# Eight cores, three layers of attention and experts: value products in runs, layer 0 in natural tile order, and a new order of work

**Trace summary.** One profiled execution on the slowest core, in us unless ns is written; L12 is line 12 of the kernel. 1 busy time (PEld: TensorE's weight loads), 2 busy tenths in 40 slices (PEclk: granted clock), 3 DMA queues, 4 the chain that ended last, 5 costly groups with the idle time before them and its releaser, 6 DMA issues.

```text
span 575.7 us, 11945 instructions; the slowest of 8 cores (569.4 to 575.7 us)
## 1 busy us (share of the span) xinstructions
PE 489.0 (85%) x4808; PEld 238.0 (41%) x4808; DVE 406.1 (71%) x748; ACT 370.4 (64%) x513; POOL 140.2 (24%) x381
## 2 busy tenths in 40 slices
PE   3667989999898999988787888989899987998965
PEld 2544357346433733552122222342234444564544
DVE  4227895976878687687679879886895738578114
ACT  2415468688677676468565676659778793756832
POOL 6235331351233033203010100040311253312110
PEclk9557899999999999699989989998899998899979
DMA  8964710022050003303200000000700033000000
GB/s 148 247 137 113 126 18 2 1 65 50 2 112 3 1 3 66 82 2 83 29 1 2 3 2 0 3 3 2 159 10 2 19 69 71 15 2 13 3 1 9
DMA packets 37232, 24.21 MB, mean 42 GB/s; under 512 B 5832, under 2 KB 35768, under 8 KB 37048
## 3 DMA queue, kind: packets, MB, share of 16 engines
q1 hardware_dynamic: 37176, 23.44, 19.7%
HBM read 14.10 MB, written 8.91 MB: 40 GB/s over the span
## 4 chain that ended last, share of the span: by engine, by line
PE 54%; DVE 21%; ACT 12%; issue 5%; POOL 3%; DMA 3%; SPq 1%; POOLq 0%; DVEq 0%; ACTq 0%
PE PS L914 16%; DVE NM L1168 15%; PE PS L893 9%; ACT EXPS L1045 8%; PE PS L1015 8%; PE PS L865 8%; PE PS L840 4%; PE PS L1024 3%; DMA scratch_parts<-PARTS 2%; PE PS L937 1%; DVE WS L1385 1%; PE PS L957 1%; PE PS L881 1%; DMA KS<-scratch_parts 1%; DVE WD L1381 1%
## 5 line engine op out<-in xcount | busy, mean ns | idle before, releaser
L1168 DVE TENSOR_REDUCE NM<-PS 128x2 f32<-128x1024 f32 (+1 forms) x248 | 293.2, 1215 | 60.5 <-PE PS L872 31.2
L1045 ACT ACTIVATE EXPS<-PS 128x1024 f32<-128x1024 f32 (+1 forms) x280 | 247.6, 933 | 90.6 <-PE PS L893 88.4
L914 PE MATMUL PS<-EXPS,V 128*32 128x256 f32 (+2 forms) x1984 | 161.3, 403 | 3.0 <-ACT EXPS L1045 2.0
L893 PE MATMUL PS<-QS,KS 64*128 64x256 bf16 (+2 forms) x992 | 104.0, 283 | 28.4 <-DVE NM L1168 16.1
L865 PE MATMUL PS<-KS,QS 64*128 64x512 bf16 (+1 forms) x544 | 100.9, 389 | 18.5 <-ACT EXPS L1045 5.9
L893 PEld LDWEIGHTS PS<-QS,KS 64*128 64x128 bf16 x992 | 32.5, 95 | 118.1 <-issue 38.4
L1455 POOL CAST CT<-NM 128x8 bf16<-128x8 f32 (+2 forms) x44 | 8.8, 200 | 249.4 <-DVE NM L1182 131.9
L914 PEld LDWEIGHTS PS<-EXPS,V 128*32 128x32 f32 x1984 | 41.7, 110 | 51.9 <-issue 35.5
L865 PEld LDWEIGHTS PS<-KS,QS 64*128 64x128 bf16 x544 | 26.2, 97 | 73.1 <-issue 24.4
L1015 PE MATMUL PS<-HID,W 128*128 128x256 f32 x228 | 55.5, 400 | 0.8 <-ACT HID L1133 0.7
L1015 PEld LDWEIGHTS PS<-HID,W 128*128 128x128 f32 x228 | 44.7, 201 | 8.9 <-ACT HID L1133 2.3
(11 more groups left out here) (121 smaller groups left out, 454.5 us busy)
## 6 DMA issues: line engine op xcount, KB each, us to landing
KS<-scratch_parts SPq DMA_DIRECT2D x16, 192.0 KB, 4.6
scratch_parts<-PARTS SPq DMA_DIRECT2D x15, 192.0 KB, 2.5
QS<-scratch_parts SPq DMA_DIRECT2D x14, 192.0 KB, 4.4
scratch_parts<-PARTS SPq DMA_DIRECT2D x18, 128.0 KB, 2.0
W<-weights SPq DMA_DIRECT2D x1, 2050.0 KB, 16.8
QS<-query_rows SPq DMA_DIRECT2D x6, 256.0 KB, 9.6
KS<-scratch_parts SPq DMA_DIRECT2D x4, 384.0 KB, 6.1
scratch_parts<-PARTS SPq DMA_DIRECT2D x3, 384.0 KB, 2.8
```

The lines of the kernel that those rows point to most:

```text
L893: last = pe.matmul(ring_bank(s, BANK, e)[:, i * n * P:(i + 1) * n * P], KS[at, par, 2 * g + q, kt * P:(kt + 1) * P], QS[at, par, 2 * g + q ...
L914: last = pe.matmul(to[32 * j:32 * j + 32, (lo - a0) * P:na * P], V[:, l % 2, kt, VW * h:VW * h + 32], exps(l, u, g, kt)[:, j, :], start=(k ...
L1045: act.activation(planes, both_banks(of, many * w).rearrange("p e (q n) -> p e q n", q=many), ACT.Exp)\
L1168: dve.tensor_reduce(least, both_banks(of, many * n).rearrange("p e (q n) -> p e q n", q=many), AXX, ALU.max, negate=True).then_inc(sm["v_r ...
```

**Timings so far.**

| | us |
|---|---|
| median of 3 runs | 576.8 (575.14 to 591.17) |
| the profiled execution | 577.47 |
| its span, the slowest core (core 5) | 575.7 |
| spans of the eight cores | 569.4 to 575.7 |

**Reference program.**

```python
x = x + 0.5 * ffn(layernorm(x))
x = x + attn(layernorm(x))        # 16 heads of 8, keys shared by 4, no mask
x = x + 0.5 * ffn(layernorm(x))
# ffn: h = rms(x); causal attention, 16 heads of 8, q and k rms-normed
#      x = x + ao (its first 32 columns zeroed); xf = rms(x); top 2 of 4 experts by gate
#      x + (sum of weighted experts, first 32 columns zeroed)
```

**Modification.**

- `values` steps cover a run of key tiles, up to 512 columns together (RUN_COLS; two tiles where a unit has two query tiles, up to four with one). All other steps that wait for or free by them go by runs. The bank of the sums is taken from the ring, which now has all eight banks, from the first run to `evac`.
- Layer 0 works in natural tile order: query tile a meets key tiles 0 to a, no mask rows. Its extra query rows (rows00, rows01 and the mask) are zeroed by two VectorE memsets, step `clear`, which the first `stack` of queries waits for. m_x of layer 0 writes to XT, and a GpSimd step `swap` blends the pair's tiles with 0 and 1 (SHARES, a small load) into own-first order for layer 1.
- `turn`'s copy moves from VectorE to ScalarE; m_u moves from VectorE to GpSimd; the second root of the statistics is a GpSimd step of its own, p_rstd.
- w_late is cut into w_up, w_mid, w_down and w_attn; these and layer 1's extra rows are planned behind the stack of keys of layer 0's second chunk, one behind the other. ScalarE takes the table of the root at the very start.
- The planner has other costs, models the TensorE clock and the DMA queue, has an urgency by kind and layer, RELUCTANCE 604.66 and CUT_RELUCTANCE 329.49: the order of the work is a new one.

```diff
 def token_tiles(r):
+    return list(range(T))
+def own_first(r):
     return [t for i in range(PAIRS) for t in (OWN[r][i], 4 * i + 1 - OWN[r][i])]
...
 def first_query(l, kt):
-    return (2 * (kt // 2), 0, kt // 2)[l]
+    return (kt, 0, kt // 2)[l]
...
+RUN_COLS = 512
+def value_steps(l, u, g):
+    runs = []
+    for kt, _, n in pieces(l, u):
+        if runs and runs[-1][2] + n * P <= RUN_COLS:
+            runs[-1][1:] = [kt, runs[-1][2] + n * P]
+        else:
+            runs.append([kt, kt, n * P])
+    return [("values", l, u, g, first, last) for first, last, _ in runs]
...
 def max_steps(l, u, g):
-        end = (k0 + nk) * P if not is_ffn(l) else (position(l, a) // 2 + 1) * 2 * P
+        end = ((a + 1) * P, (k0 + nk) * P, 2 * (a + 1) * P)[l]
...
+LATE = ["w_up", "w_mid", "w_down"] + [f"{k}1{e}" for k in ("keys", "rows") for e in range(2)] + ["w_attn"]
+        if name in LATE:
+            at = LATE.index(name)
+            after = [("d", ("load", LATE[at - 1]) if at else ("stack", 0, 1, 1))]
+        step(("load", name), ("d", ISSUE_US, after))
...
-RELUCTANCE = 3.0
+RELUCTANCE = 604.66
-CUT_RELUCTANCE = 1.0
+CUT_RELUCTANCE = 329.49
...
-    banks, bank, before, last, empties = list(range(SUMS, 8)), {}, {}, {}, {}
+    banks, bank, before, last, empties = list(range(8)), {}, {}, {}, {}
...
-            at = NTH_UNIT[l, u, g] % SUMS * BANK
+            at = ring[value_steps(l, u, g)[0]][0] * BANK
...
+                        run = [p for p in pieces(l, u) if first <= p[0] <= end]
+                        for kt, lo, n in run:
+                            for j in range(4):
+                                h = 4 * g + j
+                                last = pe.matmul(to[32 * j:32 * j + 32, (lo - a0) * P:na * P], V[:, l % 2, kt, VW * h:VW * h + 32],
+                                                 exps(l, u, g, kt)[:, j, :], start=(kt == kts[0]), stop=(kt == kts[-1]))
                         last.then_inc(sm["t_values"], 1)
...
+                act_waits.wait_ge("v_ones", sm, 1)
+                act.activation(ROOT[:, 0:1], CMP[:, 0, 0, 0:1], ACT.Sqrt)
...
+                        act.activation(CTS[0:rows, i % 2, 0:n], ring_bank(s).bitcast(BF16)[0:rows, 0:n], ACT.Copy).then_inc(sm["s_turn"], 1)
...
+                    elif s[0] == "clear":
+                        for e in range(2):
+                            rows = QS[HROWS * e + 32:HROWS * (e + 1), 0, :, :].rearrange("p m t -> p (m t)").bitcast(FP32)
+                            last = dve.memset(rows, 0.0)
+                        last.then_inc(sm["v_clear"], 1)
...
+                    elif s[0] == "swap":
+                        _, l, c = s
+                        lo, n = DONE[l][c]
+                        pool_waits.wait_ge("d_shares", sm, 16)
+                        pool_waits.wait_ge("v_x", sm, nth["v", ("m_x", l, c)])
+                        for place in range(2):
+                            at = 2 * (lo + place)
+                            share = SHARES[:, at:at + 2].unsqueeze(2).to_broadcast([P, 2, D])
+                            last = pool.tensor_tensor(XS[:, place, :, :], XT[:, :, :], share, ALU.mult)
+                        link(last)
+                        pool.tensor_tensor(x_tiles[:, lo:lo + n, :], XS[:, :, 0, :], XS[:, :, 1, :], ALU.add).then_inc(sm["g_swap"], 1)
```

More of the change, by code:

```diff
@@ L93, in additive_rows @@
             query[1, ALIBI_ROW + 2 * n + 1, h] = part
+    query[0, 0, 0, 0:2 * T] = np.stack([tiles % 2 == 0, tiles % 2 == 1], axis=1).reshape(-1)
     for p, tile in enumerate(tiles):
@@ L280 @@
[L280 to L318, removed]
+        ["keys00", "keys01", "shares"] + LATE
@@ L334 @@
+STRETCH_US, COOL, WARM = 3.413, 0.41, 0.76
+TRANSFER = {("load", "x0"): 0.8, ("load", "x1"): 0.8, ("load", "x2"): 1.5, ("load", "vectors"): 0.1, ("load", "heads"): 0.1, ("load", "shares"): 0.1,
+            ("load", "w_early"): 1.4, ("load", "w_up"): 2.5, ("load", "w_mid"): 2.8, ("load", "w_down"): 2.2, ("load", "w_attn"): 1.3,
+            ("load",): 1.7, ("p_store",): 0.8, ("stack",): 2.6, ("turn",): 0.3, ("rows2",): 3.4, ("m_x",): 0.5}
+LANDING_US = 1.7
 ISSUE_US = 0.62
-SIGNAL = {"t": 0.24, "s": 0.08, "v": 0.08, "g": 0.1}
+SIGNAL = {"t": 0.22, "s": 0.17, "v": 0.14, "g": 0.1}
@@ L408, in all_steps @@
                 exps = exps + [("g", ("diag", l, u, g, kt))]
-            v = ("values", l, u, g, kt)
-            ready = [("s", ("p_v", l, c)) for c in chunks_over(l, (kt, 1))]
-            free = [("s", ("evac",) + SEQ[i - SUMS])] if i >= SUMS else []
-            step(v, ("t", 0.03 + 0.43 * w / BANK, exps + ready + free + [value_chain, ("v", ("ones",))]))
+            known[kt] = exps
+        for v in value_steps(l, u, g):
+            run = range(v[4], v[5] + 1)
+            us = sum(0.03 + 0.85 * piece(l, u, kt)[2] * P / BANK for kt in run)
+            ready = [("s", ("p_v", l, c)) for c in chunks_over(l, (v[4], len(run)))]
+            step(v, ("t", us, [k for kt in run for k in known[kt]] + ready + [value_chain, ("v", ("ones",))]))
             value_chain = ("t", v)
@@ L571, in plan @@
     free_at = dict.fromkeys("tsvgd", 0.0)
[L572 to L573 removed]
+    banks, bank, before, last, empties = list(range(8)), {}, {}, {}, {}
+    running, start, now, table, cut, moving = [], {}, 0.0, "sqrt", "whole", 0.0
     for op in ops:
@@ L594, in plan @@
                 continue
-            cost = {}
-            for o in can:
-                cost[o] = 0.0
-                if e == "s" and table not in TABLES.get(table_of(o), (table,)):
-                    cost[o] = RELUCTANCE
-                elif e == "t" and CUT.get(o[1][0], "whole") != cut:
-                    cost[o] = CUT_RELUCTANCE
-            op = max(can, key=lambda o: way[o] - cost[o])
+            changes = {o: e == "s" and table not in TABLES.get(table_of(o), (table,)) or e == "t" and CUT.get(o[1][0], "whole") != cut
+                       for o in can}
+            shy = RELUCTANCE if e == "s" else CUT_RELUCTANCE
+            op = max(can, key=lambda o: way[o] - shy * changes[o])
             more = 0.0
-            if e == "s" and cost[op]:
+            if e == "s" and changes[op]:
                 more, table = TABLE_US, TABLES[table_of(op)][0]
             if e == "t":
-                more, cut = CUT_US * (cost[op] > 0), CUT.get(op[1][0], "whole")
+                more, cut = CUT_US * changes[op], CUT.get(op[1][0], "whole")
+                stream(now + more, now + more + slowdown(now) * ops[op][0])
+                more += (slowdown(now) - 1) * ops[op][0]
             ready[e].remove(op)
```

291 lines of the change are left out of this document (182 added, 109 removed).

**Outcome.** Change in run time: -2.7%.

The changed kernel takes 560.66 us (median; 559.31 to 568.9 in 4 runs), the kernel before, timed with it, 576.12. The ratio is 0.973, 95% interval 0.970 to 0.976: faster by 2.7%, where 548 against 576.8, 5%, was forecast. The profiled execution's slowest core is core 6, 557.6 us; the slowest of before spanned 575.7. Executions in which the cores of one die ran longer at a lower clock are left out of all ratios. The measured time is in the range (525 to 568), just outside the forecast's own (538 to 560), and has little over half of the forecast gain.

What follows compares the result with a forecast made beforehand. TensorE's instruction stream was taken to bound the body, VectorE second, DMA at the start. TensorE -17, VectorE -7.8, ScalarE -0.5, swap +2 and start -6 gave -29.3 on 577.5: 548 us, own range 538 to 560, wider range 525 to 568.

Steps and rivals of the forecast that it cites:

- the rival of the collision: Late loads delay stacks and turned maxima of layer 0's first units, 7.3 us twice, +15: 562 us; chance 0.07.
- The start: Beginning of the kernel: x normalised 5.3 us later, first stores 7.3 and table 1.3 saved; -6 in all, bounds 0 and -12.
- Value products in runs: TensorE's value products: 248 steps become 128, about 100 fewer shape changes at 0.25 us, 25 us less (bounds 16 to 42).
- That these fractions carry over is an assumption: Removed busy time counts at the end by 0.54 for TensorE, 0.30 for VectorE, 0.19 for ScalarE.
- The order itself: New urgencies by kind and layer across the kernel: priced at 0, with 10 us each way.
- The bank's wait at 0: Value sums take a bank from the ring of eight, so the wait for ScalarE's evacuation goes: priced at 0.
- The turned copies at no net change: 44 copies of turned maxima: 12.6 us leave VectorE, 16.9 us are added to ScalarE.
- The loads of tables: ScalarE's 36 table loads at 1.283 us fall to about 24 to 28, 10 fewer: 12.8 us.
- the +2 for it on the path: GpSimd's swap behind layer 0's four chunks, 2.2 us each: one put on the path, +2 (bounds 0 and 9).
- Nearly all the removed work comes off: Rival: TensorE's 31.9 us count at 0.9, -29, with order -6: about 530 us; chance 0.2.
- Swallowed: Rival: runs wait for two tiles of exponentials, replacing TensorE's saving; -12, 565 us; chance 0.15.
- Slower: Rival: ScalarE's reluctance to switch tables stops exponentials for whole expert chunks and starves TensorE: 590 us; chance 0.08.

Runs made afterwards that it cites:

- after_loads: Changed kernel with its eight late loads moved behind the third chunk's stack of keys and w_up's scaling ahead of m_ao: 563.87 us, ratio to before 0.9746.
- before_loads: Kernel before with w_late and layer 1's extra-row loads moved behind the third chunk's stack of keys, w_late's scaling ahead of m_ao: 592.25 us, ratio 1.0112.
- after_fill: after_start with the late loads placed by hand where the DMA engines were idle, behind several chunks' stacks of keys: 553.81 us, ratio to before 0.9576.
- after_best: after_fill with GpSimd's first-chunk squares and splits ahead of other chunks' statistics and m_u, memsets one step earlier: 554.81 us, ratio to before 0.9556.
- after_split: Changed kernel with all but the last tile of each value run one step earlier, 84 more changes of array shape: 570.03 us, ratio to before 0.9812.
- before_pairs: Kernel before with each value step moved back to directly ahead of the last of its run of up to 512 columns: 598.43 us, ratio 1.020.
- after_wide: Changed kernel with layer 0's maxima again taken over both key tiles of a pair for even query tiles: 562.03 us, ratio to before 0.9692.
- after_wait: Changed kernel with each head group's first value run again waiting for ScalarE's evacuation of the group before: 563.04 us, ratio to before 0.9735.
- before_turn: Kernel before with the 44 copies of turned maxima on ScalarE instead of VectorE, at their planned start times: 578.54 us, ratio 1.0021.
- after_start: Changed kernel with x first in SP's queue and the zero memsets behind the statistics and first normalisation: 555.46 us, ratio to before 0.9608.

**Why the prediction was right and where it was wrong.**

**Direction and range: right.** Faster by more than 2% had 0.78. That the number fell into the range is in part luck: a start that came out some 12 to 15 us worse than forecast was made up in part by 4 to 6 us more gain behind it, and the measured time is nearly that of the rival of the collision (562), which had 0.07.

**"The start", -6 us: wrong, and the largest miss.** It came out at some 6 to 9 us the other way by the marks. Three steps of it failed. The late loads were put down as falling "into 35 to 60 us", with 16.8 us as their length, and then priced at nothing in the sum; the chain shows their delay in stores (6.17) and keys (13.56), 11 us in all. That was the rival "the late loads collide", at 0.07, with 15 us. Its mechanism is right: in after_loads and before_loads the delay moves with the loads, and in after_fill, where they are spread out, the keys take 8.83 and 3.6 us of the mean span are won back. Its chance was far too low. Second, the first maxima came at 38.76 instead of near 34. Normalisation began at 12.79 against 12.6 forecast, but GpSimd's squares of the first chunk, which the estimate did not follow, waited behind roots and m_u, until 18.37:

```profile
14.33 1.02 POOL RR L1561
15.35 1.59 POOL UM L1580 x2
...
17.34 1.03 POOL RSTD L1569
18.37 1.17 POOL SQ L1590 x2
```

I had costed m_u as hidden "in good time before the attention output" and not asked what stood behind it on GpSimd. With x first, the memsets later and the squares ahead (after_best) the first maxima came at 33.14. Third, the old stores' 9.81 us were taken as pure loss; before_loads, where moving them won some 3 us for the first maxima and cost 1.1% of the whole, shows that the early loads were the cheaper evil. The price of the memsets was near: 6.9 us for the two against 8.0.

```profile
L1252 DVE MEMSET QS<- 32x4096 f32 x2 | 6.9, 3472 | 2.6 <-PEq L1744 1.7 <-issue 0.9
```

**"Value products in runs", 25 us of TensorE, -13.5 at the end: size near, premise incomplete.** The stretches of value products went from 230 to 124, so 106 changes of shape and not 100. TensorE's rows of value products, scores and maxima, before and after, tell where the busy time went:

```profile
L914 PE MATMUL PS<-EXPS,V 128*32 128x256 f32 (+2 forms) x1984 | 161.3, 403 | 3.0 <-ACT EXPS L1045 2.0
L893 PE MATMUL PS<-QS,KS 64*128 64x256 bf16 (+2 forms) x992 | 104.0, 283 | 28.4 <-DVE NM L1168 16.1
L865 PE MATMUL PS<-KS,QS 64*128 64x512 bf16 (+1 forms) x544 | 100.9, 389 | 18.5 <-ACT EXPS L1045 5.9
```

```profile
L998 PE MATMUL PS<-EXPS,V 128*32 128x256 f32 (+2 forms) x1984 | 135.2, 391 | 1.5 <-POOL EXPS L1524 1.4
L976 PE MATMUL PS<-QS,KS 64*128 64x256 bf16 (+2 forms) x992 | 105.7, 286 | 24.3 <-ACT EXPS L1133 12.4
L948 PE MATMUL PS<-KS,QS 64*128 64x512 bf16 (+3 forms) x544 | 99.7, 384 | 19.3 <-DVE NM L1270 7.5
```

The value products fell by 26.1 us, near the 28.4 forecast (25 and 3.4). The 3.5 us of fewer scores and maxima did not show: the two together went from 204.9 to 205.4. In all TensorE's busy time fell by 20.7, where 31.9 was forecast. One change costs 0.17 us of busy time (14.2 for 84 in after_split), below the 0.25 taken, at the lower bound of 0.16. At the end a change is worth 0.11 to 0.13 by median and mark, because more of the busy time counts than the 0.54 taken. But the same runs in the old order are 2% slower. The step "0 if a run only moves the wait" was too mild a lower bound: a loss was excluded without a reason.

**"That these fractions carry over is an assumption": it fails for TensorE.** The 0.54 gave a gain for before_pairs where there was a loss, and in the new order it is too small: 0.66 to 0.77 in after_split. For VectorE's 0.30, after_wide finds 0.16 by the median (1.4 of 8.7 us) and 0.35 by the mean span (3 of 8.7), so it is neither shown nor refuted. Behind the start the kernel gained 29 us in the slowest cores for 23.4 us less busy time of TensorE.

**"The order itself", 0 with 10 us each way: not testable as put, and too narrow.** Urgencies and reluctances together move the changed steps by 52 us. A new order fitted to the new steps is not a term that can be left at nothing with a small error. The prediction's own sign of being wrong, a body that shrinks mainly where no removed work lay, did not come: 23.4 of the 28.9 us are TensorE's busy time and 5.5 are idle time closed.

**Other prices.** The bank's wait at 0 is open between 0 and some 5 us (after_wait). The turned copies at no net change held (before_turn), and 16.9 us for them on ScalarE:

```profile
L1145 ACT ACTIVATE CTS<-PS 24x256 bf16<-24x256 bf16 (+3 forms) x44 | 16.9, 384 | 16.1 <-PE PS L964 15.7
```

VectorE's reductions fell by 10.2 us (9.7 forecast). The loads of tables fell from 36 to 31 and not to 26, 6.4 us instead of 12.8. The roots are not to blame, they took 4 loads; but 23 loads stand around the six expert chunks, where 12 were expected, since ScalarE goes back in four of them for the exponential of the routing (L1215) and in two once more for exponentials of the scores. The rows still show 1.283 us a load and no more: the load at 49.64 in the chain above is followed by its exponential at 50.93. Where the Trainium skill ("ScalarE: Activation LUTs", section What ACT_TABLE_LOAD costs) adds a drain, this trace has none to show. The swap's two products of 256 took the 0.612 expected of GpSimd, but the +2 for it on the path did not come: no step of the swap stands on the chain. m_u was costed at most 0.61 a tile and took 0.801:

```profile
L1580 POOL TENSOR_SCALAR UM<-X,MV,RSTD 128x128 f32<-128x128 f32 x12 | 9.6, 801 | 0.7 <-DVE X L1479 0.6
```

**The rivals.** "Nearly all the removed work comes off" fell by its number, 530: only 20.7 of the 31.9 us went, and the start lost. Its mechanism was nearer than the forecast's behind the first mark, where 23.4 us less work came with 28.9 us less time. "Swallowed" is what before_pairs shows for the old order, even as a loss, but the new one is not bound in that way: after_split still costs. "Slower" by the reluctance did not come: ScalarE's waits for scores fell to 74.9 us.

**What stays open.** How much the ring of eight gave the planner, how much of the 29 us is natural order and how much the new order; what the fewer table loads and the higher reluctance are worth by themselves. The first two can't be taken apart by edits that keep the order, and a new plan for each would have its own luck.

**What to carry to other kernels.**

A transfer that is "late" still needs a hole in the DMA queue: find the stretch where the DMA engines are idle and nothing small and urgent is behind it, and put it there; after_fill did this and won some 3.6 us more on top of after_start. When a list of instructions is fixed ahead, work removed and waits joined pay only with an order fitted to them; price an order's effect by an experiment and not by shares of a chain. When a step moves to an idle engine, follow what stands behind it there.

**What the runs showed of the hardware.**

A write of 3 KB issued behind 3 MB of loads took 19.36 us to land (after_loads), in a stretch in which the DMA engines were 97% busy. In the same run the two 256 KB loads of layer 1's rows took 21.3 us (median), while in the changed kernel, where small steps stand between the loads, the median of the four such loads of the whole span is 5.6:

```profile
QS<-query_rows SPq DMA_DIRECT2D x2, 256.0 KB, 21.3
```

```profile
QS<-query_rows SPq DMA_DIRECT2D x4, 256.0 KB, 5.6
```

Some of VectorE's normalisations took twice as long beside GpSimd's two-input products. Four tiles before, at 14.97, when GpSimd's root had just ended and it did nothing, and four after:

```profile
14.97 1.11 DVE L1253 TENSOR_SCALAR HN<-X,MV,RR 128x128 f32<-128x128 f32 x4 [0.53 <-POOL RSTD L1478]
```

```profile
24.70 2.22 DVE L1348 TENSOR_SCALAR HN<-X,MV,RR 128x128 f32<-128x128 f32 x4
...
24.91 1.29 POOL L1598 TENSOR_TENSOR SQ<-QK,PARTS 128x256 f32<-128x256 f32 x2 [3.22 <-ACT PARTS L1198]
```

This fits "GPSIMD Engine Reference" of the Trainium skill (section Specifications), which has the two engines share their SBUF interfaces and contend when VectorE is in a two-port mode or reads two SBUF inputs; in which mode the normalisation ran, the trace does not tell, and no run isolates the cause. Over all 24 tiles the mean only rose from 364 to 400 ns, 0.9 us in all.
